# A batch split into two halves inside each spectrum record, one half stored ahead

**Profiler page.** The page is one execution under the profiler, slowest core; times in us unless marked ns, Lnnn a source line. Parts: engine busy times, 40 slices in busy tenths (PEclk is TensorE's granted clock), DMA queues, the critical chain, the costliest instruction groups (busy, mean ns, idle before and its releaser), DMA issues. The chain is left out here.

```text
span 832.3 us, 16508 instructions
## 1 busy us (share of the span) xinstructions
PE 715.0 (86%) x5739; PEld 622.0 (75%) x5740; DVE 512.4 (62%) x1010; ACT 427.1 (51%) x822; POOL 424.5 (51%) x375
## 2 busy tenths in 40 slices
PE   3999999999999902778988989998689888999990
PEld 3888888888888802767887988676357667999980
DVE  2888888888888722445555554697688781222222
ACT  1688788787887832345444454332323222555540
POOL 3576676666766527677777777001200302565542
PEclk9999999999999965999999999999699976999995
DMA  9765457974697549755555555200000682233323
GB/s 215 204 180 139 131 154 205 249 194 127 185 238 224 224 96 258 194 168 154 143 152 145 151 153 150 80 2 2 1 1 3 248 266 81 45 50 51 50 25 90
DMA packets 76107, 112.93 MB, mean 136 GB/s; under 512 B 8695, under 2 KB 55708, under 8 KB 75676
## 3 DMA queue, kind: packets, MB, share of 16 engines
q1 hardware_dynamic: 58542, 74.83, 32.8%
q0 software_dynamic: 14336, 35.40, 16.6%
q10 hardware_dynamic: 3184, 2.10, 0.8%
HBM read 90.99 MB, written 21.32 MB: 135 GB/s over the span
## 5 line engine op out<-in xcount | busy, mean ns | idle before, releaser
L608 PE MATMUL psum<-power,tT 128*128 128x192 f32 x864 | 159.3, 342 | 59.0 <-DVE tT L741 58.7
L608 PEld LDWEIGHTS psum<-power,tT 128*128 128x128 f32 x864 | 147.0, 199 | 68.7 <-issue 44.9
L325 PE MATMUL ps<-dft,fold 112*112 112x97 f32 x1536 | 166.8, 263 | 14.0 <-POOL fold L292 14.0
L325 PEld LDWEIGHTS ps<-dft,fold 112*112 112x112 f32 x1536 | 166.1, 179 | 14.2 <-issue 14.0
L547 POOL DMA_INDIRECT rows<-power_table,rank_row x144 | 147.8, 1026 | 55.8 <-issue 55.1
L741 DVE SCALAR_TENSOR_TENSOR tT<-rows,swaps,scaled 128x384 f32<-128x384 f32 x144 | 82.4, 615 | 111.2 <-ACT scaled L663 109.4
L663 ACT ACTIVATE scaled<-rows,swaps 128x384 f32<-128x384 f32 x144 | 80.4, 607 | 130.4 <-DMA rows<-power_table,rank_row 129.5
L299 POOL TENSOR_TENSOR ss<-uv 97x388 f32<-97x388 f32 x96 | 82.2, 879 | 96.1 <-ACT uv L365 96.1
L397 DVE TENSOR_TENSOR folded<-ps,far 112x388 f32<-112x388 f32 x192 | 98.5, 554 | 42.6 <-ACT far L353 42.6
L292 POOL TENSOR_TENSOR fold<-img 112x896 f32<-112x896 f32 x48 | 103.3, 2152 | 17.9 <-DMA img<-in_x 13.4
L414 DVE TENSOR_TENSOR uv<-ps,odd 97x388 f32<-97x388 f32 x192 | 97.9, 551 | 2.6 <-ACT odd L358 2.6
(11 more groups left out here) (175 smaller groups left out, 906.5 us busy)
## 6 DMA issues: line engine op xcount, KB each, us to landing
img<-in_x SPq DMA_DIRECT2D x48, 784.0 KB, 5.3
power_table<-power SPq DMA_DIRECT2D x16, 576.0 KB
power<-in_w_tok SPq DMA_DIRECT2D x3, 1728.0 KB, 10.3
power<-in_w SPq DMA_DIRECT2D x8, 579.0 KB, 8.1
power<-in_w SPq DMA_DIRECT2D x4, 1152.0 KB, 11.1
rows<-power_table,rank_row POOLq DMA_INDIRECT x144, 3.1
power_table<-power SPq DMA_DIRECT2D x1, 1200.0 KB
power_table<-power SPq DMA_DIRECT2D x1, 1072.0 KB, 21.0
```

What stands on the lines that cost most here:

```text
L325: last = pe.matmul(ps1[0:HALF, j % 2, i, col:col + FREQ], fold[:, j // UPG % FOLD_RING, part, x0:x0 + HALF], dft[:, part * FREQ:(part + 1) ...
L608: last = pe.matmul(ps[:, q % 2, 0:DIM], points[:, j % SWAPPED, c, s].rearrange("p h b -> p (h b)"), wt[:, c, s, chunk, :], start=(chunk == ...
```

**Old kernel.**

- median of 3 runs: 843.0 us (830.82, 843.0, 844.14)
- profiled execution: 834.09 us, its span 832.3 us
- PE busy: 715.0 us, 86%
- VectorE busy: 512.4 us, 62%
- ScalarE busy: 427.1 us, 51%
- GpSimd busy: 424.5 us, 51%
- mean granted TensorE clock: 0.939
- HBM read, written: 90.99 MB, 21.32 MB

**Computes.**

```python
f = fftshift(fft2(images))                 # 64 images, 3 channels, 224 x 224
power = abs(f * mask)[crop to 192 x 192]   # mask and crop keep the low frequencies
ps = power.reshape(64, 3, 192*192)[:, :, idx]      # idx: pixels by radius, a fixed gather
tokens = ps.reshape(64, 3, 16, 2304).transpose(0, 2, 1, 3).reshape(64, 16, 3*2304)
tokens = einsum('bnf,ef->bne', tokens, W) + b      # 192 outputs
h = concatenate([cls, tokens], axis=1) + positions # 64 x 17 x 192
h = layernorm(h + causal_attention(h))
h = layernorm(h + block_with_8_experts_top_2(h))
```

**Patch.** A record's order changes from channel, sign, image (64) to channel, half of the batch, sign, image (32). One channel's part of a record is then two runs of 256 bytes. When all but the last 8 groups have their square roots, the queue stores the first half of the last channel (images 0 to 31) for all frequencies; after the last square root the three regions store the second half only. Whoever waits for a region waits for the first half too. VectorE's two operations of a step become four, each over half of the images, since its output keeps the old order. The other operations on records keep their number and size.

```diff
+HALF_BATCH = BATCH // 2
+HALF_GROUPS = PASS_GROUPS // 2
...
-    R = power[0:FREQ].rearrange("p u (k s b) -> p u k s b", s=2, b=BATCH)
+    R = power[0:FREQ].rearrange("p u (k f s b) -> p u k f s b", f=2, s=2, b=HALF_BATCH)
...
         sp.wait_ge(stored[1], STORES)
         for c in range(CHANNELS):
             sp.dma_start(wt[:, c], w_tok[:, c]).then_inc(wt_in, 16)
+        sp.wait_ge(root_done, GROUPS - HALF_GROUPS)
+        for rows in (all_but_one, last_row):
+            sp.dma_start(records[rows, :, PASSES - 1, 0:2 * HALF_BATCH],
+                         power[rows, (PASSES - 1) % R_BUFS].rearrange("p (k e) -> p k e", k=FREQ)[:, :, 0:2 * HALF_BATCH]
+                         ).then_inc(half_stored, 16)
         sp.wait_ge(root_done, GROUPS)
...
         for first, end, lo, hi in RINGS_STORED[r]:
-            sp.dma_start(records[first:end, lo:hi, p, :],
-                         power[first:end, p % R_BUFS].rearrange("p (k e) -> p k e", k=FREQ)[:, lo:hi, :]
+            sp.dma_start(records[first:end, lo:hi, p, 2 * HALF_BATCH:],
+                         power[first:end, p % R_BUFS].rearrange("p (k e) -> p k e", k=FREQ)[:, lo:hi, 2 * HALF_BATCH:]
                          ).then_inc(ring_stored[r], 16)
...
             for half in range(2):
-                kept = rows[:, j % RING, half, :].rearrange("p (d b) -> p d b", b=BATCH)
-                other = scaled[:, j % SCALED, half, :].rearrange("p (d b) -> p d b", b=BATCH)
-                last = dve.scalar_tensor_tensor(out=points[:, j % SWAPPED].rearrange("p c s h b -> p (c s) h b")[:, :, half, :],
-                                                in0=kept, scalar=swaps[:, 1, columns_of(n, half)], in1=other,
-                                                op0=ALU.mult, op1=ALU.add)
+                kept = rows[:, j % RING, half, :].rearrange("p (c f s b) -> p c f s b", f=2, s=2, b=HALF_BATCH)
+                other = scaled[:, j % SCALED, half, :].rearrange("p (c f s b) -> p c f s b", f=2, s=2, b=HALF_BATCH)
+                for f in range(2):
+                    last = dve.scalar_tensor_tensor(out=points[:, j % SWAPPED, :, :, half, f, :], in0=kept[:, :, f],
+                                                    scalar=swaps[:, 1, columns_of(n, half)], in1=other[:, :, f],
+                                                    op0=ALU.mult, op1=ALU.add)
...
         def ring_done(eng, r):
+            eng.wait_ge(half_stored, 32)
             eng.wait_ge(ring_stored[r], 16 * len(RINGS_STORED[r]))
```

More of the change, by code:

```diff
@@ L223, in spectrum @@
     stored = [sem(f"stored{p}") for p in range(PASSES - 1)]
+    half_stored = sem("half_stored")
     ring_stored = [sem(f"ring_stored{r}") for r in range(len(RINGS_STORED))]
@@ L369, in root @@
             act.wait_ge(root_room, g + 1)
-            out = R[:, bass.ds(g // PASS_GROUPS % R_BUFS, 1), :, :, bass.ds(g % PASS_GROUPS * G_IMGS, G_IMGS)]
-            act.activation(out.rearrange("p u k s i -> p (u s) i k"), ss[:, j % SS_RING], ACT.Sqrt
+            out = R[:, bass.ds(g // PASS_GROUPS % R_BUFS, 1), :, bass.ds(g % PASS_GROUPS // HALF_GROUPS, 1), :,
+                    bass.ds(g % HALF_GROUPS * G_IMGS, G_IMGS)]
+            act.activation(out.rearrange("p u k f s i -> p (u f s) i k"), ss[:, j % SS_RING], ACT.Sqrt
                            ).then_inc(root_done, 1)
@@ L428, in program_vector @@
         pipeline(dve, step, BODY_U, [(BODY_U, UNITS - BODY_U, BODY_U)], UNITS + ODD)
-    return program_sync, program_pool, program_tensor, program_scalar, program_vector, stored, root_done, ring_stored, store_ring
+    return program_sync, program_pool, program_tensor, program_scalar, program_vector, stored, root_done, half_stored, ring_stored, store_ring
 STORED_OF = [int(ring_of(rank_pairs()[0][2 * q:2 * q + 2]).max()) for q in range(BINS // 2)]
@@ L447, in tokens_of_rings @@
     scaled = sb("scaled", [P, SCALED, 2, RECORD])
-    points = W["tT_all"].rearrange("p a n -> p (a n)").rearrange("p (r c s h b) -> p r c s h b", r=SWAPPED, c=CHANNELS, s=2, h=2)
+    points = W["tT_all"].rearrange("p a n -> p (a n)").rearrange("p (r c s h f b) -> p r c s h f b", r=SWAPPED, c=CHANNELS, s=2, h=2, f=2)
     in_normed = W["normed"].rearrange("p t e -> p (t e)")
     ends_scaled = in_normed[:, 0:2 * RECORD].rearrange("p (t e n) -> p t e n", t=2, e=2)
-    patch = in_normed[:, 2 * RECORD:4 * RECORD].rearrange("p (t c s b) -> p t c s b", t=2, c=CHANNELS, s=2)
+    patch = in_normed[:, 2 * RECORD:4 * RECORD].rearrange("p (t d s b) -> p t d s b", t=2, d=2 * CHANNELS, s=2)
     tok = x_all[:, 0:BINS // 2, :]
@@ L608, in step @@
                     last = pe.matmul(ps[:, q % 2, 0:DIM],
-                                     points[:, j % SWAPPED, c, s].rearrange("p h b -> p (h b)"), wt[:, c, s, chunk, :],
+                                     points[:, j % SWAPPED, c, s].rearrange("p h f b -> p (h f b)"), wt[:, c, s, chunk, :],
                                      start=(chunk == 0 and c == 0 and s == 0),
@@ L646, in store_patch @@
             act.dma_start(table[RECORDS + t * P:RECORDS + (t + 1) * P, :],
-                          patch[:, t % 2].rearrange("p c s b -> p (c s b)")).then_inc(patch_stored[t % 2], 16)
+                          patch[:, t % 2].rearrange("p d s b -> p (d s b)")).then_inc(patch_stored[t % 2], 16)
         def scale_ends(t):
@@ L652, in scale_ends @@
             for e in range(2):
-                act.activation(ends_scaled[:, t % 2, e, :].rearrange("p (c b) -> p c b", c=CHANNELS),
-                               ends(t)[:, e, :].rearrange("p (c s b) -> p c s b", c=CHANNELS, s=2)[:, :, 1, :],
+                act.activation(ends_scaled[:, t % 2, e, :].rearrange("p (d b) -> p d b", d=2 * CHANNELS),
+                               ends(t)[:, e, :].rearrange("p (d s b) -> p d s b", d=2 * CHANNELS, s=2)[:, :, 1, :],
                                ACT.Identity, scale=swaps[:, 0, 2 * STEPS + 2 * t + e, None]).then_inc(ends_scaled_done, 1)
@@ L662, in step @@
             for half in range(2):
-                last = act.activation(scaled[:, j % SCALED, half, :].rearrange("p (c s b) -> p c s b", c=CHANNELS, s=2),
-                                      rows[:, j % RING, half, :].rearrange("p (c s b) -> p c s b", c=CHANNELS, s=2
+                last = act.activation(scaled[:, j % SCALED, half, :].rearrange("p (d s b) -> p d s b", d=2 * CHANNELS, s=2),
+                                      rows[:, j % RING, half, :].rearrange("p (d s b) -> p d s b", d=2 * CHANNELS, s=2
                                                                            )[:, :, ::-1, :], ACT.Identity,
@@ L727, in join_ends @@
                     out=patch[:, t % 2, :, e, :],
-                    in0=ends(t)[:, e, :].rearrange("p (c s b) -> p c s b", c=CHANNELS, s=2)[:, :, 0, :],
+                    in0=ends(t)[:, e, :].rearrange("p (d s b) -> p d s b", d=2 * CHANNELS, s=2)[:, :, 0, :],
                     scalar=swaps[:, 1, 2 * STEPS + 2 * t + e, None],
-                    in1=ends_scaled[:, t % 2, e, :].rearrange("p (c b) -> p c b", c=CHANNELS),
+                    in1=ends_scaled[:, t % 2, e, :].rearrange("p (d b) -> p d b", d=2 * CHANNELS),
                     op0=ALU.mult, op1=ALU.add).then_inc(patch_done, 1)
@@ L1722, in build @@
         with ExitStack() as first:
-            *spec, stored, root_done, ring_stored, store_ring = spectrum(nc, first, sem, a["x"], table, a["dft"], power, a["w_tok"], wt, wt_in,
+            *spec, stored, root_done, half_stored, ring_stored, store_ring = spectrum(nc, first, sem, a["x"], table, a["dft"], power, a["w_tok"], wt, wt_in,
                                                 load_constants)
```

**After the run.** Faster: a run takes 1.3% less time than it did.

| | before | after |
|---|---|---|
| median | 843.57 us (4 runs) | 820.41 us (4 runs, 819.18 to 840.12) |
| profiled execution, its span | 834.09, 832.3 us | 819.18, 817.4 us |
| VectorE busy | 512.4 us | 528.7 us |
| GpSimd busy | 424.5 us | 418.5 us |
| last root to first gather | 10.6 us | 7.6 us |

The ratio is 0.9873, 95% interval 0.9832 to 0.9914: 1.3% faster, about 10.6 us of some 831.

A forecast was written before the change was run, and what follows sets the result against it. The prediction took GpSimd's two waits for stores behind the last root, at most 10.6 + 4.7 us, as what moves the end. It summed 843 - 1 (first wait) - 3 (later wait, gathers) + 1 (VectorE) = 840 us, range 829 to 850.

The forecast's parts named there:

- What bounds the kernel there: Between last root and last gather: the end moves by what GpSimd's two waits lose, at most 10.6 + 4.7 us.
- the price of a short packet: Record stores: 512 bytes cost 41 ns of one queue, about 22 ns of it fixed, so 256 bytes some 31 ns.
- The first wait: Last root to first gather: the first region's 1,920 packets take 3.7 us instead of 4.9, about 1 us off.
- The later wait and the gathers that share the queues: GpSimd's gathers after the first: all regions together take 18 instead of 24 us, which should take off 2 to 4 us.
- The half ahead: Stores before the last root: takes 18 us behind the weights, from about 281, ending near 299 in idle DMA time.
- VectorE's four steps: VectorE's step goes from 1.23 to at most 2.46 us, below GpSimd's 2.6, costing at most a fraction of a microsecond.
- The other side: 256-byte packets cost as much as 512; half ahead ends at 305 or later, time about 848; over 2% slower: chance 0.04.
- The time itself: Whole kernel: 843 - 1 - 3 + 1 = 840 us, range 829 to 850.
- within 2%: Whole kernel: time changes by no more than 2%, chance 0.93; faster by over 2% had 0.03.

**Why the prediction was right in direction and too small in size.**

The change makes the kernel 1.3% faster (ratio 0.9873, interval 0.9832 to 0.9914), because half of the last channel's bytes no longer go out behind the last root. GpSimd, whose gather issues set the pace of the token stage, starts them 3.0 us sooner after the last root (7.6 against 10.6 us) and gets through them in 196.3 us, not 207.1. With the store ahead taken out and all else kept, the kernel took 1.0014 of the time before.

**What bounds the kernel there** was right: the forecast said that the end moves by GpSimd's two waits, 10.6 us for the first region and 4.7 us for a later one. Both moved, to 7.6 us and to none. But the later wait is only one form of what the stores cost there, as told below. With the half stored ahead for the first region alone the first wait was 7.5 us, the later one stayed at 4.56 us, and the ratio was 0.9939. With the half ahead for the other regions alone the first wait was 10.5 us, the later wait was gone, and the ratio was 0.9893.

**The term that was mis-sized is the price of a short packet.** The forecast split 41 ns of a 512-byte packet into 19 ns for its bytes, at the rate of the large weight load, and 22 ns fixed, and so gave a 256-byte packet 31 ns. Measured on the stores behind the root: 42.5 ns for 512 bytes and 23.6 for 256, that is some 38 ns for the bytes of the larger and 5 fixed. The weight load's rate was no measure for these stores. With each store of the first two regions split into twice the packets, nothing stored ahead, the first gather came 0.6 us later (5 ns for each packet added) and the time stayed where it was (0.9999). So the halved bytes nearly halved the stores: they occupied their issuer 19.8 us, not 37.05. The half ahead, stored for all frequencies at once, cost 19.5 ns a packet, where a 512-byte packet of that form costs 31.4.

**The first wait** was mis-sized with it: 1 us off was forecast, 3.0 us was measured. By the measured prices the first region's 1,920 packets save 1,920 / 16 x 18.9 ns = 2.3 us of it; where the other 0.7 us comes from isn't shown.

**The later wait and the gathers that share the queues** were put at 2 to 4 us together. Up to 360 us, while the stores are out and shortly after, the stop (4.4 us above the usual gap) and stretched issues (2.9 us) cost the kernel before 7.3 us; the same sum is 7.3 us, all in stretched issues, with the new order of records and nothing stored ahead, and 1.0 us in the kernel after. So 6.3 us went with the stores. The gather phase lost more, 10.8 us: the mean gather issue fell from 1,026 to 987 ns, 5.6 us over 144, but 3.6 us of that lie behind 360 us, where no store of the spectrum is out any more. Issues there add up to 5.0 us over the median in the kernel after, 7.4 us in the one that stores nothing behind the root, 6.7 to 9.1 us in the others with the same four VectorE steps and the stores split up or put back. So these 3.6 us are not shown to be the change's, and may be chance of one trace. With them left out the first wait and the later losses make 9.3 us, beside the 10.6 us of the ratio, whose interval goes from 7 to 14 us.

**The half ahead is off the path**: forecast to end near 299 us, its traffic was gone by about 293, with the last root at 297.2. Putting it ahead of the token weights changed nothing (0.9878 against 0.9873). That it goes into idle queue time was right.

**VectorE's four steps cost nothing**: the bound of 2.46 us a chunk held (measured 100.8 / 72 = 1.40); the kernel before with four steps took 0.9978 of its time (0.9949 to 1.0007). The argument may not be carried beyond four: with eight steps and the record in quarters GpSimd's issues went to 1,092 ns and the kernel took some 17 us more than with four, though VectorE still idled 60.7 us.

**The other side** that the forecast named, short packets as dear as long ones and 848 us, did not occur, by the packet prices above.

**The time itself**, 840 us, rested on the first median of 843 us. The ratio goes with a base of about 831 us, and three of the four runs after took 819 to 822, below the low end of 829. The forecast gain was 3 us, the measured one 10.6. That the change would stay within 2% was right; the direction was right for the stated reason, but a gain of 3 us would hardly have stood out from the noise.

What stays open: why a gather issue is stretched to 2 to 4.6 us now and then, and why packets of a region cost more than packets of the same size for all frequencies (42.5 against 31.4 ns). With no store at all behind the root (and wrong tokens) the first gather came after 0.9 us, but the ratio (0.9837, 0.9752 to 0.9922) can't be told from that of the change.

**What to carry to other kernels.**

Where a stage waits for stores behind the last result, count the bytes left behind it, and fit the price of a packet from two packet sizes of stores of the same form, not from a large load: here even two forms of store differed by a third at the same size. Store ahead what is ready early enough to land before the last result: a half, whose roots were ready 39 us before the last, gained 1.3%, while three quarters, ready 16 us before, came in behind the root. Compare a sum of stage times with the ratio of many runs before believing it: in one trace GpSimd's issues differ by some us where nothing was changed. Before cutting an engine's work into shorter operations further, measure the engine that shares the stage with it: four operations in place of two were free, eight, with the record in quarters, went with some 17 us.

**What the runs showed of the hardware that was not expected.**

Stores from SBUF to DRAM cost, per packet and queue, 19.5 ns at 256 bytes, 27.1 at 384 and 31.4 at 512 where all frequencies of a partition go out in one store, which is 13.1, 14.2 and 16.3 bytes per ns. Where a region of them goes out they cost 13.3 ns at 128 bytes, 23.6 at 256 and 42.5 at 512, which is 9.6, 10.8 and 12.0 bytes per ns. So the form of the store weighed as much as the size of its packets, and in both forms 3 to 8 ns of a packet did not go with its bytes.

A GpSimd gather issue of 128 records is 0.94 us at its shortest, but its mean lay between 987 and 1,126 ns in the traces read here, and over 144 issues that difference is 20 us of the kernel's time. Two kernels with eight VectorE operations a chunk, on the same data, had the longest, 1,092 and 1,126 ns; those with two or four had 987 to 1,046.
